# The third row block of W is loaded through GpSimd's DMA queue instead of SP's

## The edit

The load of block 2 moves from SP's program, where it stood second, to GpSimd's, between the memset of the zeros and the making of the identity matrix. Semaphore, size and consumers stay as they are.

```diff
@@ sync
             load_x(0)
-            load_w(2)
             load_w(3)
             load_x(1)
             load_x(2)
@@ gpsimd
         def _(pool):
+            def load_w(k):
+                nc.gpsimd.dma_start(w[:, k, :], w_d[:, k, :]).then_inc(s_w_in[k], 16)
+
             def clear_warm():
...
             clear_warm()
             clear_zeros()
+            load_w(2)
             make_ident()
             split_w(2)
             make_sign(0, 1)
```

## What the kernel has to compute

```python
# cond: B = 8, S = 128, D_IN = D_OUT = 512
output = jnp.einsum('bsi,oi->bso', hidden_states, W) + b
sign = (2 * mask - 1).astype(hidden_states.dtype)
diff = jnp.einsum('bsi,bio->bso', hidden_states, sign)
h = output + diff * coeff[:, None, None]
# ffn: F = 1376
up = h @ W_up.T
gate = jax.nn.silu(h @ W_gate.T)
y = gate * up @ W_down.T
return x + y
```

## Baseline

| | before |
|---|---|
| median of 3 runs | 209.48 us (208.61 to 209.57) |
| profiled execution | 208.5 us, span 206.7 us |
| PE busy | 200.9 us (97%) |
| DVE busy | 154.0 us (75%) |
| ACT busy | 107.0 us (52%) |
| POOL busy | 72.3 us (35%) |
| DMA | 25.59 MB, mean 124 GB/s |

### One profiled run, no edit

How to read it: one execution, slowest core, us unless ns; L and a number is a source line. 1 busy time by engine, 2 the same in 40 slices (tenths; PEclk the granted TensorE clock), 3 DMA queues, 4 the chain that set the end, 5 groups by cost and what they waited for, 6 DMA issues and landing times.

```text
span 206.7 us, 2517 instructions
## 1 busy us (share of the span) xinstructions
PE 200.9 (97%) x896; PEld 164.6 (80%) x896; DVE 154.0 (75%) x172; ACT 107.0 (52%) x146; POOL 72.3 (35%) x69
## 2 busy tenths in 40 slices
PE   7899999999999999999999999999999999999994
PEld 5478889888888888888888888887886888888882
DVE  0656598989998764565939399489999994879931
ACT  3603238566867782565475445358358656346000
POOL 2223554053076025249961997590600000000000
PEclk9999999999999999999999999999999999999999
DMA  5999998470731039441203112100000000000252
GB/s 146 390 355 413 361 281 285 119 263 34 231 125 51 0 113 442 209 128 76 89 16 128 75 57 75 74 0 2 2 0 3 0 0 0 0 3 0 101 224 80
DMA packets 8940, 25.59 MB, mean 124 GB/s; under 512 B 1120, under 2 KB 1376, under 8 KB 8800
## 3 DMA queue, kind: packets, MB, share of 16 engines
q1 hardware_dynamic: 8496, 24.78, 33.7%
q10 hardware_dynamic: 432, 0.66, 0.9%
HBM read 23.33 MB, written 2.10 MB: 123 GB/s over the span
## 4 chain that ended last, share of the span: by engine, by line
PE 92%; DMA 3%; DVE 3%; issue 1%; DVEq 0%; ACT 0%; ACTq 0%
PE q L1100 74%; DMA w<-w_dram 3%; PE q L1115 3%; PE q L1109 3%; PE q L1128 3%; PE q L1129 3%; PE q L1112 3%; PE q L1158 2%; DVE af_lo L881 1%; DVE t L898 1%; PE q L1143 1%; PE q L1147 1%; PE q L1142 1%; DVEq L24 0%; ACT w_hi L444 0%
## 5 line engine op out<-in xcount | busy, mean ns | idle before, releaser
L1100 PE MATMUL q<-ft_hi,w_hi 128*128 128x512 f32 x110 | 34.0, 390 | 0.0
L1100 PE MATMUL q<-ft_hi,w_lo 128*128 128x512 f32 x110 | 33.9, 389 | 0.0
L1100 PE MATMUL q<-ft_lo,w_hi 128*128 128x512 f32 x110 | 33.9, 389 | 0.0
L827 DVE TENSOR_TENSOR w_lo<-s_raw,w_hi 128x1280 fp32r<-128x1280 f32 x11 | 18.7, 1703 | 8.3 <-ACT w_hi L510 8.3
L1100 PEld LDWEIGHTS q<-ft_hi,w_hi 128*128 128x128 f32 x110 | 20.6, 188 | 4.6 <-ACT u L515 0.4
L1100 PEld LDWEIGHTS q<-ft_hi,w_lo 128*128 128x128 f32 x110 | 20.7, 188 | 4.3
L1100 PEld LDWEIGHTS q<-ft_lo,w_hi 128*128 128x128 f32 x110 | 20.7, 188 | 4.3
L333 POOL TENSOR_TENSOR s_raw<-s_raw 128x256 f32<-128x256 f32 x11 | 11.5, 1046 | 29.9 <-DMA s_raw<-gate_up_dram 29.9
L510 ACT CAST w_hi<-s_raw 128x1280 fp32r<-128x1280 f32 x11 | 14.0, 1269 | 12.7 <-PE q L1100 10.8
L1100 PE MATMUL q<-af_lo,df_hi 128*128 128x512 f32 x70 | 19.6, 391 | 0.5 <-DVE af_lo L881 0.5
L1100 PE MATMUL q<-af_hi,df_lo 128*128 128x512 f32 x70 | 19.5, 389 | 0.0
(11 more groups left out here) (118 smaller groups left out, 409.1 us busy)
## 6 DMA issues: line engine op xcount, KB each, us to landing
mask<-mask_dram SPq DMA_DIRECT2D x16, 512.0 KB, 7.9
s_raw<-gate_up_dram SPq DMA_DIRECT2D x11, 512.0 KB, 3.4
g_raw<-gate_up_dram SPq DMA_DIRECT2D x11, 256.0 KB, 2.9
d_raw<-down_dram SPq DMA_DIRECT2D x1, 2816.0 KB, 9.6
xT<-xT_dram SPq DMA_DIRECT2D x8, 256.0 KB, 6.5
yT_dram<-y SPq DMA_DIRECT2D x7, 256.0 KB, 2.1
w<-w_dram ACTq DMA_DIRECT2D x2, 256.0 KB, 5.0
w<-w_dram SPq DMA_DIRECT2D x2, 256.0 KB, 5.8
```

Source lines behind the costliest of these rows:

```text
L827: nc.vector.tensor_tensor(w5_lo[:, c % 2, :, :, :], s_raw[c % 2][:, 3:8, :, :], w5_hi[:, c % 2, :, :, :].bitcast(f32), ALU.subtract).then_ ...
L1100: return nc.tensor.matmul(out, stationary, moving, start=start, stop=True, skip_group_check=True)
```

## Timing with the edit

About level: a run takes 0.28% more time than it did.

| | before | after |
|---|---|---|
| median | 208.59 us (20 runs, 207.96 to 209.93) | 209.21 us (20 runs, 208.63 to 210.54) |
| ratio to before | | 1.0028, 95% interval 1.0014 to 1.0041 |
| profiled execution | 208.5 us, span 206.7 us | 209.05 us, span 207.3 us |

The medians of this comparison, side by side, differ by 0.62 us; the spans of the two profiles by 0.6 us. The kernel is slower by a little, and by more than the measurement is uncertain. The execution outside the span is 1.8 us in both.

A forecast was written before the change was run, and what follows sets the result against it. The prediction took the first 11 us to be bound by the arrival of W, with TensorE hardly waiting afterwards. It summed 209.48 + 0.5 + 0.1 = 210.1 us, range 209.0 to 212.0.

The forecast's parts named there:

- No change by the half-per-cent bound: Whole kernel: 210.1 us against 209.48 counts as unchanged; chance of staying within half a per cent 0.52.
- A third queue takes its share from ScalarE's, and block 1 (the second of four) lands 0.5 us later: Early loads of W: ScalarE's queue share falls from about a third to 0.27, its transfer takes 2.8 us, not 2.3.
- Block 2 costs nothing, as up to 0.7 us more than SP's flight is hidden: Moved load: issued at 1.30, wanted near 7.77, so 6.5 us for a transfer taking 5.8 on SP's queue.
- The rival forecast: Moved load starts late, lands near 9.8, not 7.7; ScalarE and TensorE stand 2 us; 211.5 us, slower (chance 0.38).
- GpSimd's own time to issue costs nothing: GpSimd's program, early: it was idle until 8.38 us, so issuing the load there adds 0 us.
- SP's later loads start some 0.45 us earlier, and nothing gains: SP's fourth W block, x 1 and masks start 0.45 us earlier; TensorE awaits only that block before 10 us, copied in order.
- The forecast's further 0.1 us for one more queue: Term of the sum: 0.1 us added to the kernel's time for having one more queue.

## Afterwards

### Why the prediction failed in its steps and came near in size by luck

**The main cause.** The load of block 2 of W (the third of four), moved to GpSimd's queue, is in flight for 6.76 us instead of 5.5 and lands at 8.05 us instead of about 6.7, and ScalarE, which copies the blocks in order, stands 0.27 us for it. TensorE uses block 2 0.34 us later (8.74 against 8.40) and block 3 0.39 us later (9.30 against 8.91), and as it waits for almost nothing afterwards, the end moves too. With block 3, wanted 0.5 us later, sent through GpSimd in the same place instead, the ratio to the kernel before was 0.9986 (0.9968 to 1.0004) and not 1.0028 (1.0014 to 1.0041). With GpSimd's load of block 2 issued another 0.89 us later, behind the identity matrix, TensorE used block 2 1.44 us later than before, and the kernel took 211.0 us (ratio 1.0112, 1.0077 to 1.0147). Part of that is a lower granted clock in four of its six executions; the two at full clock took 210.28 and 210.39 us against 208.71.

**The rise came out near by luck; its terms were wrong.** A rise of 0.6 us was forecast, and 0.62 us were measured between the medians of one comparison. The forecast was counted from 209.48 us, the median of three executions, where twenty gave 208.59; so its 210.1 us stands 0.9 us above the measured 209.21. "No change by the half-per-cent bound" holds as a bound, but the interval excludes 1: the kernel did get slower. The forecast put 0.5 us on block 1 and nothing on block 2; it was the other way round.

- *A third queue takes its share from ScalarE's, and block 1 (the second of four) lands 0.5 us later.* This step failed. The copy of block 1 began at 7.18 us instead of 7.16. GpSimd's queue moved no byte before 5.2 us, and by then ScalarE's queue had moved 0.36 MB of its two blocks' 0.52, against 0.31 before; the sharing of the time after 5.2 us fell on GpSimd's own transfer instead. The forecast's division assumed that all queues were active from 4.8 us. It also put in 350 GB/s where the rows read 320; with 320 the term would have been 0.7 us.
- *Block 2 costs nothing, as up to 0.7 us more than SP's flight is hidden.* This step failed too. The moment at which block 2 is wanted was reckoned well: ScalarE was through with block 1 at 7.80, 6.5 us after the issue. The 5.8 us taken for SP's flight were the median of blocks 2 and 3; block 2 alone took 5.5, so 1.0 us more was hidden. But GpSimd's flight was 6.76 us, 1.26 us longer, and the 0.27 us beyond the hidden part are the cost that the forecast had at nothing. Two executions with only x 0 and the four blocks in flight put 0.74 us of the 1.26 on GpSimd's queue itself and leave 0.52 us to the loads behind it.
- *The rival forecast: GpSimd's transfer starts late, block 2 lands at 9.8 instead of 7.7 us, and ScalarE's in-order copies stand for 2 us.* This was the right mechanism, with a wrong size: it landed at 8.05, and the stand was 0.27 us. Without the change it landed at about 6.7; near 7.7 is where block 3 landed. Issued at 2.18 us, GpSimd's load made ScalarE stand 1.57 us.
- *GpSimd's own time to issue costs nothing.* Right: 0.71 us ahead of the identity matrix, and GpSimd still waited 6.02 us afterwards for its subtraction.
- *SP's later loads start some 0.45 us earlier, and nothing gains.* Right: the load of x 1 was issued at 1.65 instead of 2.11 us, but took 6.8 us instead of 6.3 and landed no earlier, and no wait of TensorE became shorter.
- *The forecast's further 0.1 us for one more queue.* No run shows this term: the time outside the span was 1.8 us with the queue in use and without.

**What stays open.** 0.17 us of the span's 0.6 us arise between 67 and 153 us. In single profiles, a subtraction of VectorE near 126 us takes 1.56 us before and 1.72 us after:

```profile
125.84 1.56 DVE L827 TENSOR_TENSOR w_lo<-s_raw,w_hi 128x1280 fp32r<-128x1280 f32 x1 [0.39 <-ACT w_hi L510]
```

```profile
126.22 1.72 DVE L830 TENSOR_TENSOR w_lo<-s_raw,w_hi 128x1280 fp32r<-128x1280 f32 x1 [0.40 <-ACT w_hi L513]
```

SP issues the next gate-and-up weights when that subtraction is done, GpSimd starts on the chunk later, and near 141 us TensorE's weight load waits 0.6 us for ScalarE instead of 0.4. This doesn't hang on GpSimd's queue as such. With block 2 on that queue the subtraction took 1.97 to 2.06 us in three other kernels (GpSimd's load first, behind the identity matrix, or with SP's later loads held), but with block 2 on SP's queue and SP's later loads held it took 2.04 us as well:

```profile
129.40 2.04 DVE L829 TENSOR_TENSOR w_lo<-s_raw,w_hi 128x1280 fp32r<-128x1280 f32 x1 [0.61 <-ACT w_hi L512]
```

With block 3 moved it took 1.53 us, with the coefficients moved 1.57. Why it becomes longer wasn't tried, so these 0.17 us are not shown to come from block 2. Nor is it settled why GpSimd's queue moves its first packet so late. The size of the load isn't it: the coefficients' 4 KB, issued there at 1.29 us, had their first packets between 5.2 and 5.4 us too. Nor is it other work: GpSimd was through with the identity matrix at 2.75 us, and VectorE ran nothing before 4.87 us.

The Trainium skill, in "DMA: Bandwidth & Descriptors", section "SWDGE vs HWDGE vs iDMA", says that the queues of GpSimd and those of SP and ScalarE feed different internal queues of each engine, between which the engine takes turns. The trace agrees in kind: from 5.2 us three queues have packets in the same stretch, and without the loads behind it GpSimd's transfer was 0.82 us shorter.

### What to carry to other kernels

Before a load is moved to another queue, compare the time from its issue to the moment at which its consumer wants it with the flight on the new queue, not with that on the old one: here it was wanted 6.5 us after the issue and the flight took 6.76 us, and one block further down the order nearly the same flight (6.7 us) was free. If early loads must be spread over a third queue, give it the one that is wanted last. SP's saved issue time of 0.45 us bought nothing: x 1, issued that much earlier, landed at 8.4 to 8.5 us either way. A small load is no neutral filler: with the coefficients' 4 KB on GpSimd's queue the kernel took 211.33 us against 208.71; look at such a load's packets before it is put ahead of loads that matter. And when a delay early in the kernel costs more than its own length, look at TensorE's granted clock behind it.

### What the runs showed of the hardware

- GpSimd's queue moved its first packet 3.9 us after the issue with the change (1.29 to 5.2 us), 3.6 us after it with SP's later loads held back (1.29 to about 4.9 us), and at least 5.0 us after it where it was issued at 2.18 us (none before 7.2 us). In the same kernel SP's queue, issued at 0.74 us, moved its first packets between 1.6 and 1.8 us, about 1.0 us after the issue; ScalarE's, issued at 0.75 us, between 2.0 and 2.2 us, about 1.35 us after it. The sequencer's row for GpSimd's load was 0.71 us, for SP's 0.43 us.
- The Trainium skill, "DMA: Bandwidth & Descriptors", section "Anatomy of one DMA — SWDGE (gpsimd) path", fits one such transfer, in us, by 2.0 + bytes / 436e3; an estimate by it for 256 KB is 2.6 us. The trace shows 6.76 us, and 5.94 us with only four other transfers of the same size about; the measurement decides.
- With 32 bytes repeated into each of 128 partitions (4 KB) through GpSimd's queue, the load's packets took a quarter of the time of 16 engines for 2.4 us, and the engines moved 168 GB/s where they had moved 379.
- After TensorE had stood 1.93 us near 10 us in that kernel, its granted clock was 0.50 (1.2 GHz) from 12 to 15 us. After a wait of 1.45 us, in the kernel with the load behind the identity matrix, it stayed at 1.00 in the profiled execution, while four of the six executions had a mean of 0.992.
- A load put first in GpSimd's program was issued at 1.25 us all the same, after 0.80 us of idle time, while a memset in that place starts at 0.74 us.
